# Masked attention with residual and LayerNorm: two blocks of attention in one piece, one attention bank copied out by ScalarE

## What was changed

Attention of two blocks is done in one piece, in every second block; the other blocks hold projections or other items, mostly two in one piece. One projection of a batch moves into the phase before (`prj_early`). Attention has one bank instead of two, which ScalarE copies to `raw` when a half is done, and `normalise` reads `raw`; the ring has seven banks instead of six. The mask row `mrow` has a place for each half. Row sums and the steps behind them stand one block later. The last phase keeps attention block by block from its fifth block on.

```diff
-
+    end = last and pp == 1
     extra = {
-        0: {0: [("prj", 0)], 1: [("prj", 1)], 2: [("v", 3), ("split", 0)], 3: [("prj", 2)], 4: [("prj", 3)], 5: [("o", 0)],
-            6: [("o", 1), ("conv", 0)], 7: [("o", 2)]},
-        1: {0: [("prj", 0), ("split", 1)], 1: [("o", 3), ("conv", 1)], 2: [("prj", 1)], 3: [("prj", 2), ("dev", 0), ("conv", 2)],
-            4: [("prj", 3), ("dev", 1)], 5: [("v", 0), ("scale", 0)], 6: [("v", 1), ("scale", 2), ("scale", 4)],
-            7: [("v", 2), ("scale", 6), ("conv", 3)]},
+        0: {1: [("v", 2), ("v", 3)], 3: [("prj", 1), ("prj", 2)], 5: [("o", 0), ("o", 1), ("split", 0)], 6: [("conv", 0)],
+            7: [("o", 2), ("prj", 3)]},
+        1: {0: [("split", 1)], 1: [("prj", 0), ("prj", 1), ("conv", 1)], 3: [("o", 3), ("prj", 2), ("dev", 0)], 4: [("conv", 2)],
+            5: [("prj", 3), ("prj_early", 0), ("dev", 1), ("scale", 0)], 6: [("scale", 2), ("conv", 3)],
+            7: [("v", 0), ("v", 1), ("scale", 4), ("scale", 6)]},
     }[pp]
-    after = {0: {0: [("norm", 0)], 4: [("norm", 1)], 6: [("st", 0)]},
-             1: {0: [("norm", 0)], 1: [("st", 1), ("st", 2)], 2: [("agg", 0)], 3: [("st", 3)], 4: [("norm", 1), ("agg", 1)]}}[pp]
+    after = {0: {1: [("norm", 0)], 5: [("norm", 1)], 6: [("st", 0), ("st", 1)]},
+             1: {1: [("norm", 0)], 2: [("st", 2), ("agg", 0)], 4: [("st", 3), ("agg", 1)], 5: [("norm", 1)]}}[pp]
     if first:
 
-        extra = {0: [("v", 3), ("conv", 3)], 1: [("prj", 0), ("split_w", 0)], 2: [("prj", 1)], 3: [("prj", 2)],
-                 4: [("prj", 3), ("split", 0)], 6: [("conv", 0)]}
+        extra = {0: [("conv", 3)], 1: [("v", 3), ("prj", 0), ("split_w", 0)], 3: [("prj", 1), ("prj", 2)], 5: [("split", 0)],
+                 6: [("conv", 0)], 7: [("prj", 3)]}
         after = {}
-    if last and pp == 1:
+    if end:
 
         extra = {0: [("o", 3)], 2: [("dev", 0), ("dev", 1)], 4: [("scale", 0), ("scale", 2)], 5: [("scale", 4), ("scale", 6)]}
-        after = {0: [("norm", 0)], 1: [("st", 1), ("st", 2)], 2: [("st", 3), ("agg", 0), ("agg", 1)], 4: [("norm", 1)]}
+        after = {0: [("norm", 0)], 1: [("st", 2)], 2: [("st", 3), ("agg", 0), ("agg", 1)], 4: [("norm", 1)]}
     blocks = []
     for n in range(8):
         order = [("mt", 0)] if first and n == 0 else []
-        attention = [("att", n - 1)] if n else [("att_before", 7)]
-        if last and pp == 1 and n == 7:
-            order += [("s", (n, 0)), ("s", (n, 1))] + attention
+        if n == 0:
+            attention = [("att_before", 6), ("att_before", 7)]
+        elif end and n > 4:
+            attention = [("att", n - 1)]
+        else:
+            attention = [("att", n - 2), ("att", n - 1)] if n % 2 == 0 else []
+        items = extra.get(n, [])
+        if end and n == 7:
+            order += [("s", (n, 0)), ("s", (n, 1))] + attention + after.get(n, []) + items
         elif n % 4 == 3:
-            order += [("max", (n, 0)), ("max", (n, 1))] + attention + [("s", (n, 0)), ("s", (n, 1)), ("mt", n // 4 + 1)]
+            order += [("max", (n, 0)), ("max", (n, 1))] + attention + after.get(n, []) + items
+            order += [("mt", n // 4 + 1), ("s", (n, 0)), ("s", (n, 1))]
         else:
             order += [("max", (n, 0)), ("s", (n, 0)), ("s", (n, 1)), ("max", (n, 1))] + attention
-        order += after.get(n, [])
-        if n % 4 == 1:
-            order.append(("l", 0 if n > 4 else 1))
-        order += extra.get(n, [])
-        if n % 4 == 2:
+            if n % 4 == 0:
+                order.append(("raw", 0 if n else 1))
+            order += after.get(n, [])
+            if n % 4 == row_sums_at(end):
+                order.append(("l", 0 if n > 4 else 1))
+            order += items
+        if n % 4 == row_sums_at(end) + 1:
             order.append(("newton", 0 if n > 4 else 1))
         blocks.append(order)
     return blocks
+
+
+def row_sums_at(end):
+
+    return 1 if end else 2
...
-BANKS_OF = {"s": 2, "max": 2, "prj": 1, "mt": 1, "v": 1, "o": 1, "l": 1}
+BANKS_OF = {"s": 2, "max": 2, "prj": 1, "prj_early": 1, "mt": 1, "v": 1, "o": 1, "l": 1}
...
-        mrow = sb("mrow", [P, HALF], F32R)
+        mrow = sb("mrow", [P, 2, HALF], F32R)
...
+        raw = sb("raw", [P, 2, HALF])
...
-        all_banks = [psum(f"ps{i}", [P, HALF]) for i in range(6)]
-        ot_ps = psum("ot_ps", [P, 2, HALF])
+        all_banks = [psum(f"ps{i}", [P, HALF]) for i in range(7)]
+        ot_ps = psum("ot_ps", [P, HALF])
...
-                    nc.tensor.matmul(banks[h][:], sel[own], mrow[own], start=False, stop=True).then_inc(S["st_full"], 1)
+                    nc.tensor.matmul(banks[h][:], sel[own], mrow[own, f], start=False, stop=True).then_inc(S["st_full"], 1)
...
-                if j == 0 and s > 0:
-                    pe.wait_ge(S["n_done"], n_half(s - 1, f))
+                if j == 0 and s + f > 0:
+                    pe.wait_ge(S["ot_out"], n_half(s, f) - 1)
...
-                    last = nc.tensor.matmul(ot_ps[h * DH:(h + 1) * DH, f], v_sb[:, j, c:c + DH], probs[n % RING][:, h, a],
+                    last = nc.tensor.matmul(ot_ps[h * DH:(h + 1) * DH], v_sb[:, j, c:c + DH], probs[n % RING][:, h, a],
...
+                        elif kind == "prj_early":
+                            project(b + 1, pp, idx, banks[0])
...
-                nc.vector.tensor_tensor(out=mrow[rows].rearrange("p (t q) -> p t q", q=P),
+                nc.vector.tensor_tensor(out=mrow[rows, f % 2].rearrange("p (t q) -> p t q", q=P),
...
-                dve.wait_ge(S["pv_done"], n_tile(s, 4 * f + 3))
+                dve.wait_ge(S["ot_out"], n_half(s, f))
...
-                nc.vector.tensor_tensor(out=ot[:, s % 2, fs], in0=ot_ps[:, f], in1=rsum[:, fs], op=ALU.mult).then_inc(S["n_done"], 1)
+                nc.vector.tensor_tensor(out=ot[:, s % 2, fs], in0=raw[:, f], in1=rsum[:, fs], op=ALU.mult).then_inc(S["n_done"], 1)
...
+            def attention(s, f):
+                act.wait_ge(S["pv_done"], n_tile(s, 4 * f + 3))
+                if s > 0:
+                    act.wait_ge(S["n_done"], n_half(s - 1, f))
+                nc.scalar.copy(raw[:, f], ot_ps[:]).then_inc(S["ot_out"], 1)
...
+                        elif kind == "raw":
+                            attention(s - idx, idx)
...
-                        if n % 4 == 1 and s - f >= 0:
+                        if n % 4 == row_sums_at(last and pp == 1) and s - f >= 0:
                             ratio(n_half(s - f, f), queries)
...
-                        if n % 4 == 2 and s - f >= 0:
+                        if n % 4 == row_sums_at(last and pp == 1) + 1 and s - f >= 0:
                             exact(n_half(s - f, f), queries)
```

More of the change, by code:

```diff
@@ L193, in masked_attention_residual_norm @@
         shift = sb("shift", [P, T])
-        all_banks = [psum(f"ps{i}", [P, HALF]) for i in range(6)]
-        ot_ps = psum("ot_ps", [P, 2, HALF])
+        all_banks = [psum(f"ps{i}", [P, HALF]) for i in range(7)]
+        ot_ps = psum("ot_ps", [P, HALF])
         names = ("wq_in wk_in wv_in wo_in bias_in xt_first wq2_in wk2_in xt0_in xt1_in adj_in0 adj_in1 adj_in2 mask0_in mask1_in mask2_in mask3_in x0_in x1_in out0_st out1_st w_pool "
-                 "ident_set const_set sel_set st_full pv_done max_full mt_full prj_full prj_out v_full l_full o_full "
+                 "ident_set const_set sel_set st_full pv_done ot_out max_full mt_full prj_full prj_out v_full l_full o_full "
                  "masked max_red m_done mrow_done lo_done n_done half_done l_copied r_near newton y_sum y_stat y_aggr "
@@ L252, in bank_free @@
                 return S["prj_out"], n_prj(s + 1, idx)
+            if kind == "prj_early":
+                return S["prj_out"], n_prj(s + 2, idx)
             if kind == "v":
@@ L259, in present @@
         def present(kind, idx, pp, first, last):
-            if kind == "prj":
+            if kind in ("prj", "prj_early"):
                 return not last or pp == 0
@@ L267, in present @@
                 return not (last and pp == 1)
-            if kind in ("att_before", "norm") or kind in ("l", "newton") and idx == 1:
+            if kind in ("att_before", "norm") or kind in ("l", "newton", "raw") and idx == 1:
                 return not (first and pp == 0)
@@ L565, in _ @@
             end = 2 * B - 1
-            pe.wait_ge(S["n_done"], n_half(end, 0))
-            sums_at = [ot_ps[:, 0, 0:HALF // 2], take("l", 1, B, 0)[0][:, 0:HALF // 2]]
+            sums_at = [take("l", 1, B, 0)[0][:, 0:HALF // 2] for _ in range(2)]
             def add_sums(part, start=False, stop=False):
@@ L581, in _ @@
             bank, = take("o", 0, B, 0)
+            pe.wait_ge(S["n_done"], n_half(end, 0))
             output(0, bank)
@@ L728, in _ @@
             drive(body)
-            ring.take("l", 1, B, 0)
+            sums_at = [ring.take("l", 1, B, 0)[0][0] for _ in range(2)]
             out_banks = [ring.take("o", c, B, 0)[0][0] for c in range(4)]
@@ L735, in _ @@
             dve.wait_ge(S["l_full"], n_half(2 * B - 1, 1))
```

(20 more changed lines are left out.)

## What the kernel has to compute

```python
q, k, v = [split_heads(x @ W) for W in (Wq, Wk, Wv)]           # (8, 4, 1024, 64), f32
sim = jnp.einsum('bhid,bhjd->bhij', q, k) * 64 ** -0.5
sim = jnp.where(adj[:, None], sim, -jnp.finfo(sim.dtype).max)
attn = jax.nn.softmax(sim, axis=-1)
out = jnp.einsum('bhij,bhjd->bhid', attn, v).transpose(0, 2, 1, 3).reshape(8, 1024, 256)
y = x + out @ Wo + bo
return (y - mean(y)) / sqrt(var(y) + 1e-5)                      # over the 256 features
```

## Where the time went without the edit

| what | before |
|---|---|
| median of 3 runs | 861.73 us (861.5 to 861.73) |
| profiled execution | 861.63 us, span 859.8 us |
| TensorE matmul (PE) busy | 841.0 us, 98% |
| VectorE (DVE) busy | 749.3 us, 87% |
| ScalarE (ACT) busy | 570.4 us, 66% |
| GpSimd (POOL) busy | 774.8 us, 90% |
| granted clock of TensorE | 0.996 of full speed |

### Profiler output for the unedited kernel

One profiled execution on the slowest core, in us unless ns is written; L12 is line 12 of the kernel. 1 busy time (PEld: TensorE's weight loads), 2 busy tenths in 40 slices (PEclk: granted clock), 3 DMA queues, 4 the chain that ended last, 5 costly groups with the idle time before them and its releaser, 6 DMA issues.

```text
span 859.8 us, 15187 instructions
## 1 busy us (share of the span) xinstructions
PE 841.0 (98%) x5134; PEld 468.4 (54%) x5134; DVE 749.3 (87%) x1845; ACT 570.4 (66%) x944; POOL 774.8 (90%) x497
## 2 busy tenths in 40 slices
PE   9999999999999999999999999999999999999986
PEld 4445565555555555555565556555555555655443
DVE  4889888898889988989888998889988898888966
ACT  5667757567765687657775677666786567764472
POOL 3599999999999999999999999999999999999793
PEclk9999999999999999999999999999999999999998
DMA  6031120000500005000140002301031000400022
GB/s 202 8 104 32 56 86 26 13 26 13 172 26 14 26 13 172 26 13 26 38 148 26 14 28 65 117 26 36 15 111 62 13 1 14 133 4 1 1 77 71
DMA packets 40555, 44.09 MB, mean 51 GB/s; under 512 B 1952, under 2 KB 36384, under 8 KB 40480
## 3 DMA queue, kind: packets, MB, share of 16 engines
q1 hardware_dynamic: 39936, 42.87, 15.4%
q10 hardware_dynamic: 544, 0.26, 0.1%
HBM read 34.73 MB, written 8.39 MB: 50 GB/s over the span
## 4 chain that ended last, share of the span: by engine, by line
PE 89%; DVE 5%; ACT 4%; issue 1%; POOL 0%; DVEq 0%; ACTq 0%; POOLq 0%
PE ot_ps L409 26%; PE ps L391 20%; PE ps L426 10%; PE ps L456 9%; PE ps L397 6%; PE ps L494 6%; PE ps L468 5%; ACT probs L774 3%; PE ps L486 3%; DVE ps L604 2%; DVE ps L619 2%; PE ps L441 2%; PE ps L432 1%; PE ps L478 1%; PE ps L538 0%
## 5 line engine op out<-in xcount | busy, mean ns | idle before, releaser
L975 POOL TENSOR_TENSOR psums<-psums,probs 128x1024 f32<-128x1024 f32 x188 | 447.9, 2383 | 21.8 <-ACT probs L774 9.3
L774 ACT ACTIVATE probs<-ps 128x512 f32<-128x512 f32 x512 | 290.8, 597 | 187.7 <-DVE ps L604 178.1
L619 DVE CUSTOM_DVE_ANT_0 ps<-ps,mask_n 128x512 f32<-128x512 f32 x512 | 341.6, 714 | 71.2 <-PE ps L426 70.4
L604 DVE SCALAR_TENSOR_TENSOR ps<-mask_t,ps 128x512 f32<-128x512 uint8 x512 | 321.1, 694 | 13.0 <-PE ps L397 12.9
L409 PE MATMUL ot_ps<-probs,v_sb 128*64 128x512 f32 x1024 | 248.2, 605 | 0.3 <-DVE ot L646 0.3
L391 PE MATMUL ps<-staged 64*128 64x512 f32 x1536 | 227.0, 398 | 6.1 <-ACT probs L774 5.3
L391 PEld LDWEIGHTS ps<-staged 64*128 64x128 f32 x1536 | 144.6, 185 | 62.2 <-DVE mx L619 24.6
L409 PEld LDWEIGHTS ot_ps<-probs,v_sb 128*64 128x64 f32 x1024 | 62.1, 136 | 110.8 <-issue 107.8
L426 PE MATMUL ps<-staged 64*128 64x512 f32 x512 | 115.1, 461 | 2.0 <-DVE mx L619 0.7
L397 PE MATMUL ps<-mrow,sel 64*128 64x512 f32 x512 | 103.9, 394 | 0.0
L972 POOL TENSOR_TENSOR psums<-probs 128x1024 f32<-128x1024 f32 x32 | 76.4, 2389 | 21.0 <-ACT probs L774 21.0
(11 more groups left out here) (97 smaller groups left out, 774.2 us busy)
## 6 DMA issues: line engine op xcount, KB each, us to landing
adj_u<-in_adj_dram SPq DMA_DIRECT2D x32, 256.0 KB, 4.3
mask_t<-in_adjt_dram SPq DMA_DIRECT2D x32, 256.0 KB, 4.5
y<-in_x_dram SPq DMA_DIRECT2D x16, 512.0 KB, 4.0
xt_sb<-in_xt_dram SPq DMA_DIRECT2D x15, 512.0 KB, 3.6
out_dram<-y SPq DMA_DIRECT2D x14, 512.0 KB, 3.3
out_dram<-y SPq DMA_DIRECT2D x4, 256.0 KB, 2.4
xt_sb<-in_xt_dram SPq DMA_DIRECT2D x2, 256.0 KB, 3.4
wv<-in_wv_dram SPq DMA_DIRECT2D x1, 256.0 KB, 6.5
```

Of the source, the lines that this page charges most:

```text
L604: nc.vector.scalar_tensor_tensor(out=banks[h][:], in0=mask_t[:, j, f * HALF:(f + 1) * HALF], scalar=-1.0, in1=banks[h][:], op0=ALU.add, op ...
L619: nc.vector.tensor_tensor_reduce(out=banks[h][:], in0=banks[h][:], in1=mask_n[:, i, a * HALF:(a + 1) * HALF], scale=1.0, scalar=-3.0e38, o ...
L774: nc.scalar.activation(probs[n % RING][:, h, a], banks[h][:], ACT.Exp, scale=SCALE * BIG).then_inc(S["p_ready"], 1)
L975: nc.gpsimd.tensor_tensor(out=psums[:, :, f], in0=psums[:, :, f], in1=both[:, :, a], op=ALU.add).then_inc(S["sum_done"], 1)
```

## A guess before measuring

The prediction took TensorE as the bound, busy 99.72 of 100 us. About 120 fewer shape changes at 0.18 us take off 21.6 us, hence 840; GpSimd's lateness gives back 1 to 2 us: 841 us, range 835 to 850.

## Timing with the edit

Slower: a run takes 4.2% more time than it did.

The changed kernel takes 897.57 us (median of 4 runs, 895.26 to 899.93) against 861.62 us of the kernel before on the same chip. The ratio is 1.042, 95% interval 1.040 to 1.043: 36 us slower, where 21 us faster had been forecast.

A forecast was written before the change was run, and what follows sets the result against it.

The forecast's parts named there:

- That TensorE bounds the kernel, and that its work stays the same: TensorE, steady 100 us window: busy 99.72 us, against GpSimd 94.39, VectorE 89.38, ScalarE 69.02; only its shape changes become fewer.
- The price of a change of shape (0.15 to 0.21 us) and the number saved (8 in a phase): TensorE switching operand shapes: 25 changes a phase become 17, about 120 fewer in all at 0.18 us, saving 21.6 us.
- The stretch between two pieces of scores keeps its length: Between TensorE's score pieces: 3.7 us of double attention or 3.1 of two projections, against 1.9 plus 1.6 before.
- The ring has a bank more: PSUM ring: an additional bank, a further reason VectorE should not run dry more than before; no time given.
- GpSimd's lateness, put at 1 to 2 us through the low parts of the projections and the row sums: GpSimd's 94.39 us must fit into about 97.3, 97% busy; some lateness reaches TensorE, taking back 1 to 2 us.
- The way to the other side that the prediction named: Banks unreturned, VectorE and ScalarE behind: 1.7 us in each of 16 phases, ending at 866 us; slower: 0.06.

## Afterwards

### Why the prediction was wrong

The main cause of the outcome is the new order of steps, on the banks that there are for it. (The ring is the row of PSUM banks that TensorE's products, attention's apart, go to in turn; a bank is free again when VectorE or ScalarE has read it.) With the new lists of steps alone, on two attention banks and a ring of six, the kernel took 919.8 us against 861.6: 58 us more. The new memory alone (one attention bank, ScalarE's copy, a seventh bank in the ring) took 862.1 us, no change. In the new order the copy added 1.2 us, the normalise step's read of it from SBUF 12.4, and moving one bank from attention to the ring gave back 36 us (933.5 to 897.6 us). Together that is the measured 897.6 us.

**That TensorE bounds the kernel, and that its work stays the same: right, and not enough.** It had been busy for 99.7 of 100 us, and over the whole kernel it is busy for as long as before (840.5 against 841.0 us). But it now stands still for 57.6 us instead of 18.8. The scores and maxima that it makes take VectorE 1.2 to 1.3 us a step, and VectorE's 89.4 of 100 us, with GpSimd's 94.4, leave room only if each gets its work evenly.

**The price of a change of shape (0.15 to 0.21 us) and the number saved (8 in a phase): right in mechanism and about right in size.** Both orders were run with VectorE relieved (its mask step on half of the columns), the new one also with four of ScalarE's LayerNorm steps moved behind the exponentials. On the chain of one batch in the middle, attention then has 28.64 us against 29.92 in the old order, the maxima 10.30 against 11.87, the transposed maxima 1.21 against 1.68 and the products for the values 6.13 against 6.29 (the pieces of the line added up); the output products took 0.29 more. That is 3.2 us less, where 2.9 us per batch had been forecast. But the scores took 24.1 against 21.7 us and the waits on the chain grew: the gain is made and given back in the same batch. That the scores are slower because banks come late is a reading of the trace, and no run shows it by itself. The Trainium skill, TensorEngine Tiling (Array Packing), Key Properties, says that changing the tiling mode drains TensorE; the trace agrees in so far as each change cost 0.15 to 0.21 us.

**"The stretch between two pieces of scores keeps its length", and so VectorE should not run dry more: this is the step that failed.** It compared double attention (3.7 us) with attention and one item (3.5 us), and left out that the row sums come on top and that in the fourth and eighth block the scores stand behind the items. In the trace after, 8.7 us pass there from the last scores to the next, with three steps of maxima between. Before, it was 6.3 us at the same place and with the same three steps (447.17 to 453.49 us, across two single pieces of attention and a product for the values), and behind it two steps of scores were followed by an item of 1.4 us, where now six steps follow at once and want twelve banks of seven. With the new lists of steps and the old memory, VectorE stood still for 164.5 us in place of 110.5, at the same work. With the seventh bank it is 114.1 us, hardly more than before; but with the same memory and work in the old order it is 78.7, so the new order takes 35 us there too. TensorE's waits in the changed kernel say where this comes out: 21.6 us in 30 waits for a bank within the runs of scores (0.4 us in most, and 1.9 us once in a batch, where ScalarE does four LayerNorm steps ahead of its exponentials), and 10.2 us in 7 waits behind the normalise step.

That the new order needs VectorE's pace and the banks is shown twice. Relieving VectorE by half of its mask step gave 31.5 us in the new order and 8.8 us in the old; and the bank moved to the ring was worth 36 us. That double attention takes more than it gives is shown by putting attention of one block back into each block: 17.3 us faster (880.3 us), although that makes more changes of shape. But the length of the longest stretch is not the price. In that faster kernel the stretches still last 8.6 to 9.0 us; and with the scores put ahead of the items in the fourth and eighth block they fall to 6.5 us, and the kernel takes 906.2 us, as maxima wait for a projection just made (28.6 us). How the order's loss is shared between double attention, the pairs of items and their places stays open beyond these 17.3 of the 36 us.

**"The ring has a bank more": counted as spare, and it is not.** The new order needs it (36 us hang on it) and still waits for banks with it.

**The read of the attention copy from SBUF was not counted.** Normalise with both inputs in SBUF took 1.85 us instead of 0.68, 36 us of VectorE in all. With only this operand changed, in the new order with six banks, the time rose by 12.4 us; in the old order the whole of it disappeared in slack. In the changed kernel, with seven banks, TensorE waits 10.2 us in all behind this step, but what the operand costs there was not measured alone. So it is a part of the loss, and without the new order it costs nothing. The Trainium skill, SBUF — State Buffer, Who interferes with whom, says that a VectorE instruction with two SBUF inputs and a GpSimd instruction that reads SBUF contend, and that the shared pair of ports is an exclusive lock. By that rule normalise lasts until the addition it meets has ended, and the trace agrees: 2.76 us where it began 0.16 us behind one of 2.38 us, to end 0.54 us after it.

**GpSimd's lateness, put at 1 to 2 us through the low parts of the projections and the row sums: the wrong path.** Apart from 1.0 us at the start, as before, no wait of TensorE in the changed kernel is for GpSimd itself. It came through others: ScalarE's exponentials waited 17.9 us for a probability buffer that GpSimd had still to add up (9.3 before), and normalise was held as said. Even with VectorE relieved, the new order took 866.0 us against 853.0 of the old. TensorE's wait of 1.9 to 2.3 us per batch behind ScalarE's LayerNorm steps was taken away besides, and that gave only 1.8 us, as a wait of 1.3 to 1.8 us behind normalise, held by GpSimd (busy for 96.4 of 100 us), came in its place. Of the 11 us that remain, 6.6 lie in the last phase: between its last two transposed maxima this kernel took 29.8 us against 23.2 in the old order with VectorE relieved. What the rest consists of stays open. In the change itself the same piece took 30.3 us against 24.9 before.

The way to the other side that the prediction named, banks unreturned and engines behind at one or two places of each phase, is what happened. It was put at 866 us (its own terms, 840 and 16 times 1.7, make 867) with a chance of 6%, and came to 897.6; the 1.7 us a phase had no row behind it.

### What to carry to other kernels

When TensorE's output goes through a ring of banks that slower engines empty, count for each piece of other work how long the ring feeds the engine behind it, and how many banks the burst behind it wants; look at every gap of the new order, the longest above all, and not at the sum of one pair of pieces. A gap longer than before is a warning and not yet a price: here the kernel with single attention kept gaps of 8.6 us and more and was still 17.3 us faster. A saving of 0.18 us at a place is easily lost to a wait for a bank. Where three engines are busy for over 89 of 100 us, taking one wait away may only show the next: price a reordering alone (58 us here) before joining it with a change of memory that hides a part of its cost (36 us were left).

### What the runs showed of the hardware

- A VectorE multiplication of 128x512 took 0.68 us with one input in PSUM, and 0.88 to 2.87 us with both in SBUF beside GpSimd's additions in the changed kernel: where it met one, it ended 0.4 to 0.6 us behind it. GpSimd's next one then took up to 2.86 us instead of 2.38. In the new order with six banks the same instruction took 0.68 us where it began between two additions.
- Behind six waits of TensorE of 1.9 us the granted clock fell from 2.4 towards 1.2 GHz for a few us three times (once to a mean of 0.75 and 0.82 in two windows of 4 us) and three times not. With a fourth fall, between 40 and 836 us, that adds up to 6.9 us, as the length of windows of 4 us times the clock that was missing.
- A wait of TensorE for a free bank appears as "issue" on the chain where the profile names no releaser; that it was such a wait is read from the exponentials that ended just before and from the count of banks, not from a run.
